# A state-space mixer on one core: where TensorE's loop jumps, how wide its score products are, and when it turns features into states

## The diff under test

Three things change, all in TensorE's program. A score product is written in two matmuls of 64 output partitions where it was four of 32. In `main`, the second rotation of a group comes before `to_heads` of the group before it. And the loop is turned: its body is now `tail` followed by `main` of the next chunk, and it jumps back from the end of `main` to the front of `tail`; the first `main` and the last `tail` of the old loop stand outside it. The order of chunks is the same.

```diff
@@ products @@
-                            for part in range(0, T, T // 4):
-                                m = mm(cbank[j ^ b][part:part + T // 4, (2 * q + j) * T:(2 * q + j + 1) * T],
-                                       bh[r, g % 2, q, tok + part:tok + part + T // 4], ch[r, g % 2, q, tok:tok + T],
+                            for part in range(0, T, T // 2):
+                                m = mm(cbank[j ^ b][part:part + T // 2, (2 * q + j) * T:(2 * q + j + 1) * T],
+                                       bh[r, g % 2, q, tok + part:tok + part + T // 2], ch[r, g % 2, q, tok:tok + T],
                                        start=True, stop=True, skip_group_check=True)
@@ main @@
                         project(gp0, (g + 1) * P).then_inc(x_mm.sem, 1)
                     elif pre:
                         turn_u(n, 0)
+                    if g + 1 < NG:
+                        rotate(it, g + 1, 0, 1)
                     if g:
                         pe.wait_ge(gate_ok.sem, gate_ok.at(it, g + 1))
                         to_heads(it, g - 1)
-                    if g + 1 < NG:
-                        rotate(it, g + 1, 0, 1)
                     outputs(it, 2 * g + 1)
@@ the end of TensorE's program @@
             pe.wait_ge(loaded, 16 * n_loads)
             pe.wait_ge(ind_ready, 4)
-            loop(pe, main, tail)
+            tail(0, False, True)
+            for it in range(1, min(n_iter, 2)):
+                main(it, True)
+            if n_iter > 2:
+                with nc.Fori(1, n_iter - 1, engines=bass.OrderedEngineSet([pe.engine]), hint_back_edge=True) as it:
+                    tail(it, True, True)
+                    main(it + 1, True)
+            if n_iter > 1:
+                tail(n_iter - 1, True, True)
+            main(n_iter, False)
+            tail(n_iter, True, False)
```

## What the kernel has to compute

```python
# u: (4, 4096, 512); 32 heads of 32 channels, 64 states each
proj = einsum('bsd,kd->bsk', u, W_in)
z, x, B_raw, C_raw, dd_dt, dd_A, trap_raw, angles = split(proj)
Bm, Cm = rot(rms(B_raw) + B_bias), rot(rms(C_raw) + C_bias)   # rotated by cos/sin of the angles
a = g * exp(A * dt) + 0.5 * trap;  gdtB = (g * dt) * Bm
def step(h, (a_t, gb_t, c_t, x_t)):                           # over the 4096 positions
    h = a_t * h + x_t (outer) gb_t
    y = einsum('bhpn,bhn->bhp', h, c_t) + D * x_t
out = einsum('bsk,dk->bsd', y * silu(z), W_out)
# feed-forward: 64 units, each with its own 16-wide hidden layer, then (64 -> 512)
result = u + mixer(layernorm(u)) + ffn(layernorm(u))
```

## Baseline

| | |
|---|---|
| time, median of 3 runs | 4619.97 us (4616.38 to 4631.64) |
| profiled execution: its time, its span | 4630.63 us, 4628.8 us |
| granted TensorE clock | 0.99 of full speed |
| TensorE matmuls | 4389.0 us busy (95%), 70336 instructions |
| TensorE weight loads | 2834.3 us (61%), 70336 instructions |
| VectorE | 3846.5 us (83%) |
| ScalarE | 3176.3 us (69%) |
| GpSimd | 1986.9 us (43%) |
| chain that ended last | TensorE 85%, VectorE 6%, issue 5%, ScalarE 2% |

### Its profile

One profiled execution on the slowest core, in us unless ns is written; L12 is line 12 of the kernel. 1 busy time (PEld: TensorE's weight loads), 2 busy tenths in 40 slices (PEclk: granted clock), 3 DMA queues, 4 the chain that ended last, 5 costly groups with the idle time before them and its releaser, 6 DMA issues.

```text
span 4628.8 us, 178465 instructions
## 1 busy us (share of the span) xinstructions
PE 4389.0 (95%) x70336; PEld 2834.3 (61%) x70336; DVE 3846.5 (83%) x6716; ACT 3176.3 (69%) x7560; POOL 1986.9 (43%) x1676
## 2 busy tenths in 40 slices
PE   1899999999999999999999999999999999999999
PEld 0566666666665666666666666666666666666666
DVE  6888888888888888888888888888888888888886
ACT  3676677676676666776676776777767667767675
POOL 2443344443445333444344454433444344444334
PEclk9999999999999999999999999999999999999999
DMA  3333323333223333233332233332233332233322
GB/s 112 95 119 103 98 69 98 121 117 97 95 71 107 119 103 98 71 96 121 112 99 96 73 108 121 107 99 82 84 114 119 103 98 70 97 121 112 98 83 77
DMA packets 364242, 460.89 MB, mean 100 GB/s; under 512 B 15267, under 2 KB 277667, under 8 KB 362915
## 3 DMA queue, kind: packets, MB, share of 16 engines
q1 hardware_dynamic: 363622, 450.86, 30.2%
HBM read 413.05 MB, written 37.75 MB: 97 GB/s over the span
## 4 chain that ended last, share of the span: by engine, by line
PE 85%; DVE 6%; issue 5%; ACT 2%; DMA 1%; SPq 1%; DVEq 0%; ACTq 0%; POOL 0%
PE bank L1087 30%; PE bank L1117 9%; PE four L1180 6%; PE bank L1237 5%; PE four L1258 5%; PE four L1136 5%; PE four L1251 5%; PE four L1250 5%; PE four L1145 4%; PE bank L1162 3%; PE bank L1152 3%; DVE ld L846 2%; ACT ld L545 1%; PE four L1096 1%; DVE arena L830 1%
## 5 line engine op out<-in xcount | busy, mean ns | idle before, releaser
L545 ACT ACTIVATE ld<-ld,gw 128x128 f32<-128x128 f32 x3072 | 936.0, 389 | 57.3 <-POOL ld L472 53.5
L1087 PE MATMUL bank<-x_hi,w_hi 128*128 128x512 f16 x2304 | 878.9, 381 | 7.1 <-DVE yc L1027 5.3
L1087 PE MATMUL bank<-x_lo,w_hi 128*128 128x512 f16 x2304 | 876.5, 380 | 0.0
L1087 PE MATMUL bank<-x_hi,w_lo 128*128 128x512 f16 x2304 | 875.8, 380 | 0.0
L487 POOL TENSOR_TENSOR state<-state,dec 128x256 f32<-128x256 f32 x256 | 162.0, 633 | 1160.0 <-PE four L1145 1150.4
L846 DVE TENSOR_TENSOR ld<-bank,ld 128x512 f32<-128x512 f32 x768 | 492.8, 683 | 168.3 <-PE bank L1117 168.2
L472 POOL TENSOR_SCALAR_AFFINE_SELECT ld<-ld 128x1024 f32<-128x1024 f32 x384 | 433.2, 1136 | 461.7 <-DMA ld<-cum_all 461.7
L1117 PE MATMUL bank<-arena 64*32 64x128 f32 x32768 | 596.2, 276 | 35.8 <-DVE arena L819 18.8
L560 ACT ACTIVATE sig<-bank,scales 128x512 f32<-128x512 f32 x256 | 175.8, 687 | 547.6 <-PE bank L1087 547.3
L1117 PEld LDWEIGHTS bank<-arena 64*32 64x32 f32 x32768 | 485.5, 107 | 86.5 <-issue 60.1
L819 DVE SCALAR_TENSOR_TENSOR arena<-four,scales,cshare 128x512 f32<-128x512 f32 x512 | 381.0, 744 | 163.5 <-PE four L1180 163.5
(11 more groups left out here) (169 smaller groups left out, 8938.0 us busy)
## 6 DMA issues: line engine op xcount, KB each, us to landing
ld<-cum_all SPq DMA_DIRECT2D x384, 512.0 KB, 4.2
ecum<-ecum_all SPq DMA_DIRECT2D x256, 256.0 KB
arena<-cum_all SPq DMA_DIRECT2D x128, 512.0 KB, 6.6
xn<-in_u_dram SPq DMA_DIRECT2D x32, 1024.0 KB, 10.4
res<-in_u_dram SPq DMA_DIRECT2D x128, 256.0 KB, 5.6
out_dram<-res SPq DMA_DIRECT2D x128, 256.0 KB, 2.1
arena<-in_w_in_dram SPq DMA_DIRECT2D x4, 1216.0 KB, 8.9
wo<-in_w_out_dram SPq DMA_DIRECT2D x1, 2048.0 KB
```

What stands on the lines that cost most here:

```text
L545: e = nc.scalar.activation(v, v, ACT.Exp, bias=gw[:, 2 * i + b, h:h + 1])
L1087: m = mm(bank[:, :], w[:, k, c0:c0 + P], x[:, k, :], start=(k == 0 and i == 0), stop=(k == KD - 1 and i == 2))
```

## On the chip

Faster: a run takes 1.5% less time than it did.

The changed kernel takes 4551.41 us (median of 4 runs, 4549.94 to 4555.14) against 4618.18 us before (4613.62 to 4631.64, 4 runs): ratio 0.9852, with a 95% interval of 0.983 to 0.9873, so about 67 us faster.

A forecast was written before the change was run, and what follows sets the result against it. The prediction took TensorE, busy for 95% of the span, to bound the kernel. From 4620 us it took 66 (long stall), 15 (halves) and 10 (order), giving 4529; it predicted 4530 us, 4470 to 4605 in 8 of 10 cases.

The forecast's parts named there:

- the long stall: TensorE's wait ahead of a state product, 2.14 us in each of 31 rounds; forecast to go, -66 us.
- TensorE sets the time: Whole kernel: TensorE is busy for 95% of the span, so its savings or losses in every chunk go straight into the total.
- sparse code stands behind the jump: Loop's jump put in front of the tail: 512-column projections behind it use far fewer instructions per us; long stall goes, -66 us.
- The short stall of 0.55 us: TensorE's wait ahead of a score product in 31 rounds, 17.0 us in all; forecast to move to the tail, probably unchanged.
- Halves save 15 us: Score products as 32 matmuls of 64 columns, four tiles at a time: -0.03 us each, times 512 products, -15 us.
- The order saves 10 us: Features behind the second rotation no longer follow a projection: 0.05 us saved in 6 places of 32 chunks, -10 us.
- The other side of the forecast: Score halves take 1.24 us, +51 us over 512 products, and the long stall only moves: 4661 us; slower had chance 0.10.

## Afterwards

### Why the prediction was right, and its reason only in part

The main cause of the 67 us is that TensorE no longer stands waiting for its own instructions, 83.3 us of waits before and none after. Two things did that: where the loop's code lies against the blocks of 256 instructions in which it is fetched, worth 41 of the 67 us by itself, and the halves (a score product in two matmuls, where the quarters are four), with which the rest of the long stall goes. With halves it made no difference which code stands behind the jump (ratio 0.9844 in the old loop, 0.9852 in the turned one). Before, the loop's closing branch was the first instruction of a block, and it took 3.48 us (median of 31); after, in slot 217 of its block, it takes 0.36 us. Moving the unchanged kernel before by 30 slots, so that the branch came to slot 226, made it 41 us faster (4571.83 against 4612.69 us, ratio 0.9909, 0.989 to 0.9927). Moving the unchanged new kernel so that its branch came to slot 0 made it 4666.84 us, 115 us slower than it is, and slower than the old one. There the stalls stand right behind the branch (79.7 us), which again takes 3.35 us, so the branch's own part is shown. In the old kernel only 14.1 of the 41 us were waits right behind the branch; 24.0 us went at later block boundaries, which moved as well, and for these the branch's part is not shown.

The Trainium skill (Runtime: NRT & Kernel Launch, Instruction fetch mechanics) says that a taken branch whose target is not at hand has to wait for its block; the trace agrees for the branch in slot 0: in all 30 taken branches before, a packet starts inside the branch, which ends about 1.4 us behind the packet. Why the target is at hand when the branch stands in slots 217 to 234, the traces do not show. Both loops are written with a hint for the jump back (`hint_back_edge=True`), and no run left it out.

- **TensorE sets the time, so stalls in every chunk count in full.** Right in kind. The stalls for issue fell from 83.3 us to nothing, and the time by 67 us. Part came back: VectorE, with less time per chunk, became late at a rotation of group 1 (the one behind the transposes of x) and at the output products (+46.0 us of waits, less 18.8 us that went elsewhere). In the chain that ended last TensorE has 64% after, where it had 85%.
- **The long stall goes since sparse code stands behind the jump.** The stall went, but not for that reason. It does not stand behind the jump: the first round, entered with no jump, has it too (1.4 us), and so has the last chunk, behind a branch that is not taken (1.5 us); and with the loop turned and quarters kept, when the jump lies some 55 us back, 23.6 to 29.5 us of it are left at the same place of the chunk, 12 us behind the first score matmul. The old loop, merely moved, kept 35.9 us of it. It is gone in all four kernels with halves, among them the old loop with halves and the new order, its branch clear of the edge, which takes 4544.89 us (0.9844, 0.9823 to 0.9865) against 0.9852 for the whole change. The prediction had the half of it right that dense code outruns the supply. Why the block comes late there stays open; in all 31 stalls of the kernel before the DMA engines were fully busy (share 1.06 to 1.09), and no run changed their load.
- **The short stall of 0.55 us probably moves to the tail unchanged.** Wrong. It was the visible end of a branch of 3.48 us behind 2.6 us of queued projection (30 of the 31; the last one, 1.5 us, is the long stall of the last chunk), and it went because the branch became short. Had the branch stayed in slot 0, it would have cost more in the new place, 2.75 us a round, as the moved new kernel shows.
- **Halves save 15 us, as tiles run four at a time.** The size fits, 14 us (ratio 0.9882 with quarters, 0.9852 with halves, intervals that overlap), but that is luck: the reason does not hold. The forecast set 1.14 us for the quarters, a duration, against distances from start to start; by these quarters took 1.07 us and halves 1.04 us, and the halves begin 0.13 us later behind the state products. TensorE's busy time is no shorter with halves (4358.6 us, 4354.8 us with quarters). With quarters TensorE waits 29.5 us for instructions in the score products of the new loop, with halves it does not: as far as halves save time, it is by fewer instructions to fetch.
- **The order saves 10 us.** The 0.11 us a place is in the timeline (1.25 us became 1.14), and in TensorE's busy time: with the old order put back it is 19.7 us longer with halves, and 23.1 us with quarters. In the time the order was worth 15 us with halves (0.9884 with the old order, intervals overlap) and nothing clear of noise with quarters (0.9886 old, 0.9882 new). Not settled.
- **Left out of the sum:** the clock. Behind 15 of the 31 long stalls of before, and behind 20 of the 29 in the new kernel with its branch in slot 0, the granted clock was at 0.50, the 1.2 GHz level, for some 3 us. Of the 115 us that the badly placed branch costs the new kernel, 41.0 us are longer busy time. In the change itself TensorE's busy time fell by 30.4 us: by 11.1 us with the turn of the loop alone (4377.9 us), and by the rest with the order. The clock's share is within the 11.1 us; its mean is 0.996 where it was 0.990.
- **The other side of the forecast**, halves at the rate of the features' products and a stall that only moves (4661 us): the halves did not take 1.24 us. But a stall that moves can cost that much, 4666.84 us, by nothing but the code's place in memory.

So the sum was 22 us too good (4529 against 4551.41 us): the stalls were in it with 66 us and gave 83.3 and the clock's share, while the waits on VectorE that took some of it back were not in it. That these came so near to each other is luck.

### What to carry to other kernels

Where a wait for "issue" comes once per round, look at the duration of the loop's closing branch in that engine's queue and at the instruction packets around it, before reordering work: 3.5 us against 0.36 us told here whether TensorE waited for the target, and setting the slot of the loop's head moves it without touching the program. Any edit that changes the number of instructions in or ahead of the loop moves the branch too, so time an edit of a loop with the branch's slot held clear of a block's edge, or its gain may be the slot's. Fewer, larger instructions may also help an engine whose small matmuls use up its code faster than it comes; here the gain, some 14 us, is not clear of noise.

### What the runs showed of the hardware

- A taken compare-and-branch of TensorE's queue takes 0.36 to 0.44 us with the branch in slots 217 to 234 of a block (medians of six kernels) and 3.35 to 3.48 us in slot 0 (two kernels). The Trainium skill (Advanced Engine Details and Errata, Control Flow Timing) gives about 108 ns; no taken branch of TensorE was that short here, the one not taken took 88 ns.
- TensorE can run dry with no jump near: in the kernel before 2.14 us a round, 10.8 us into `main`, also in the first round, which no jump precedes, and each time while the DMA engines were fully busy (share 1.06 to 1.09). It was 1.20 us a round when the code was moved by 30 slots, up to 1.2 us at a time with the jump 55 us back, and nothing with half the instructions in the score products.
- A pause of 2 to 3 us can cost more than itself: the granted clock then showed 0.50 for two whole windows of 1 us with TensorE busy throughout, and in the badly placed new kernel the longer busy time added half as much again (41.0 us on 79.7 us).
